# Adding the second array of expert results by accumulating DMAs from GpSimd's queue

### Which function is being tuned?

```python
w = jnp.zeros((T, E)).at[jnp.arange(T)[:, None], top_idx].add(top_scores)   # two experts per token
combined = jnp.einsum('teh,te->th', eo * 0.1, w)
shared = (gelu(xf @ sw_up + sb_up) @ sw_down + sb_down) * 0.1
out = (shared + combined).reshape(b, s, h)
out = out / (jnp.max(jnp.abs(out), axis=-1, keepdims=True) + 1e-06)
...
x = x + gb * out
```

### Which lines change?

The second array is no longer loaded into SBUF, and VectorE no longer adds it. Instead GpSimd, once the first array's chunk has landed in `acc`, issues a DMA that reads the second array's chunk from DRAM and adds it onto `acc` in SBUF. Each such DMA moves 256 KB, in rows of 512 bytes. Three are issued ahead of the loop, and each pass of the loop issues the one for three chunks ahead before it waits for its own sum. One semaphore for each chunk, counted by the DMA, takes the place of the semaphore that VectorE's addition raised.

```diff
@@ -417,7 +417,6 @@
-        second = qk[:, 0:NT * D].rearrange("p (n d) -> p n d", n=NT)
@@ -543,7 +542,7 @@
-        summed = sem("summed")
+        summed = [sem(f"summed{c}") for c in range(NC)]
@@ -716,7 +715,6 @@
             for c in range(NC):
                 sp.dma_start(acc[:, 4 * c:4 * c + 4, :], res[:, 0, 4 * c:4 * c + 4, :]).then_inc(results_loaded[c], 16)
-                sp.dma_start(second[:, 4 * c:4 * c + 4, :], res[:, 1, 4 * c:4 * c + 4, :]).then_inc(results_loaded[c], 16)
@@ -906,8 +904,19 @@
             pool.wait_ge(gate_scaled, 1)
+            res = result_dram.rearrange("(r n p) d -> p r n d", r=2, p=P)
+
+            def add_second(c):
+                pool.wait_ge(results_loaded[c], 16)
+                pool.dma_start(acc[:, 4 * c:4 * c + 4, :], res[:, 1, 4 * c:4 * c + 4, :], accum_op=ALU.add)\
+                    .then_inc(summed[c], 16)
+
+            for c in range(3):
+                add_second(c)
             for m in range(NC):
-                pool.wait_ge(summed, m + 1)
+                if m + 3 < NC:
+                    add_second(m + 3)
+                pool.wait_ge(summed[m], 16)
                 pool.tensor_tensor(fin[:, m, :, :], acc[:, 4 * m:4 * m + 4, :],
                                    gate_tenth[:, m // 2:m // 2 + 1, :].broadcast_to([P, 4, D]), ALU.mult)\
                     .then_inc(gated, 1)
@@ -1692,10 +1701,7 @@
                 if m < NC:
                     cc = m % 2
-                    dve.wait_ge(results_loaded[m], 32)
-                    sums = acc[:, 4 * m:4 * m + 4, :]
-                    dve.tensor_tensor(sums, sums, second[:, 4 * m:4 * m + 4, :], ALU.add).then_inc(summed, 1)
-                    dve.wait_ge(summed, m + 1)
+                    dve.wait_ge(summed[m], 16)
                     dve.tensor_reduce(amax[:, cc, :], acc[:, 4 * m:4 * m + 4, :], AX.X, ALU.max,
                                       apply_absolute_value=True).then_inc(fin_step, 1)
```

### What does the profiler show before the change?

The page is one execution under the profiler, slowest core; times in us unless marked ns, Lnnn a source line. Parts: engine busy times, 40 slices in busy tenths (PEclk is TensorE's granted clock), DMA queues, the critical chain, the costliest instruction groups (busy, mean ns, idle before and its releaser), DMA issues.

```text
span 945.0 us, 17781 instructions
## 1 busy us (share of the span) xinstructions
PE 800.1 (85%) x5518; PEld 473.2 (50%) x5518; DVE 559.4 (59%) x1237; ACT 476.6 (50%) x978; POOL 405.6 (43%) x492
## 2 busy tenths in 40 slices
PE   4649999998999996999998999887999099999920
PEld 4413444443444543444454444233777089999920
DVE  3269877677877884877785877029502024444428
ACT  0300666665675572766664676654542055555500
POOL 2200252212335243343336352220477648888863
PEclk9955899899999997999998999897997599999975
DMA  5161422543001311010311000033014225455536
GB/s 103 47 167 49 125 70 69 158 127 110 20 18 36 119 36 54 2 36 19 119 52 52 2 2 1 2 106 96 29 51 122 81 46 76 63 70 67 67 85 182
DMA packets 76992, 64.61 MB, mean 68 GB/s; under 512 B 11193, under 2 KB 72130, under 8 KB 74482
## 3 DMA queue, kind: packets, MB, share of 16 engines
q1 hardware_dynamic: 57010, 51.94, 19.2%
q0 software_dynamic: 13280, 8.48, 6.6%
q10 hardware_dynamic: 6624, 3.21, 1.4%
HBM read 36.87 MB, written 27.15 MB: 68 GB/s over the span
## 4 chain that ended last, share of the span: by engine, by line
PE 70%; issue 8%; DVE 7%; ACT 6%; DMA 5%; POOL 2%; SPq 1%; ACTq 1%; POOLq 0%; DVEq 0%
PE bank L1205 15%; PE bank L1138 12%; PE bank L1189 10%; PE bank L1355 7%; PE bank L1338 7%; ACT probs L970 4%; PE bank L1275 3%; PE bank L1283 3%; DMA QK<-qk_parts 3%; PE bank L1141 2%; DVE rowmax L1461 2%; PE bank L1215 1%; PE bank L1320 1%; PE bank L1113 1%; PE bank L1330 1%
## 5 line engine op out<-in xcount | busy, mean ns | idle before, releaser
L1461 DVE TENSOR_REDUCE rowmax<-bank 128x1 f32<-128x512 f32 (+3 forms) x608 | 363.0, 654 | 124.2 <-PE bank L1141 86.2
L970 ACT ACTIVATE probs<-bank 128x512 f32<-128x512 f32 (+1 forms) x608 | 301.3, 593 | 142.2 <-PE bank L1189 140.7
L1138 PE MATMUL bank<-QK 72*128 72x512 bf16 (+3 forms) x768 | 230.9, 352 | 17.3 <-DMA QK<-qk_parts 17.3
L1189 PE MATMUL bank<-QK 75*128 75x512 bf16 (+3 forms) x768 | 211.7, 339 | 18.5 <-ACT probs L970 10.9
L1205 PE MATMUL bank<-probs,vg 128*32 128x512 f32 (+3 forms) x1536 | 156.3, 525 | 1.1 <-POOL probs L845 1.1
L845 POOL TENSOR_SCALAR_AFFINE_SELECT probs<-probs 128x512 f32<-128x512 f32 x128 | 80.3, 638 | 164.9 <-ACT probs L970 155.0
L898 POOL DMA_INDIRECT routed_results<-QK x78 | 121.8, 1561 | 38.0 <-issue 37.7
L1138 PEld LDWEIGHTS bank<-QK 72*128 72x128 bf16 x768 | 74.3, 101 | 125.2 <-issue 54.4
L1189 PEld LDWEIGHTS bank<-QK 75*128 75x128 bf16 x768 | 72.0, 100 | 99.3 <-ACT probs L970 58.7
L1141 PE MATMUL bank<-maskb,identb 128*128 128x128 bf16 x512 | 105.1, 233 | 0.0
L808 POOL TENSOR_SCALAR gparts<-gmax 128x32 bf16<-128x32 f32 x16 | 4.7, 295 | 186.9 <-DVE gmax L1468 186.9
(11 more groups left out here) (186 smaller groups left out, 747.3 us busy)
## 6 DMA issues: line engine op xcount, KB each, us to landing
QK<-qk_parts SPq DMA_DIRECT2D x96, 192.0 KB
qk_parts<-parts SPq DMA_DIRECT2D x16, 384.0 KB, 2.6
routed_rows<-empty_row SPq DMA_DIRECT2D x13, 390.0 KB, 4.8
QK<-routed_rows SPq DMA_DIRECT2D x39, 130.0 KB, 2.3
QK<-in_up_w SPq DMA_DIRECT2D x1, 2048.0 KB, 9.5
v_all<-in_down_w SPq DMA_DIRECT2D x8, 256.0 KB, 7.4
routed_results<-y_all ACTq DMA_DIRECT2D x8, 256.0 KB, 2.3
y_all<-routed_results SPq DMA_DIRECT2D x8, 256.0 KB, 4.6
```

What stands on the lines that cost most here:

```text
L970: act.activation(pr4[:, u % PR, h:h + pack(w), 0:w], exp_bank[XBANK[nx][0]][:, 0:w * pack(w)].rearrange("p (h t) -> p h t", h=pack(w)), AC ...
L1138: m = mm(bank[:, w * n:w * n + w], QS4[0:KA, q % NG, h0 + n, P * i:P * i + P], KS4[0:KA, q % NG, h0 + n, c0:c0 + w], start=True, stop=not ...
L1189: m = mm(exp_bank[bank][:, w * n:w * n + w], KS4[0:KB, q, h + n, P * j:P * j + P], QS4[0:KB, q, h + n, t0:t0 + w], start=True, stop=True)
L1461: dve.tensor_reduce(rowmax[:, q % 2, h0:h0 + nh, i, c0 // CH], row_bank[RBANK[NR * (q % NG) + f][0]][:, 0:w * nh].rearrange("p (h s) -> p ...
```

### What were the times without the change?

| | |
|---|---|
| time, median of 3 runs | 940.95 us (940.06 to 942.98) |
| the profiled execution's own time | 946.81 us |
| its span in the profile | 945.0 us |
| TensorE busy | 800.1 us (85%) |
| VectorE busy | 559.4 us (59%) |
| ScalarE busy | 476.6 us (50%) |
| GpSimd busy | 405.6 us (43%) |
| mean DMA rate | 68 GB/s |

### What was predicted before the run?

GpSimd's issues and products were taken to set most of the final stage's pace: 925.5 + 4 x 3.2 + 2 x 2.45 + 1.3 + 1.1 = 945.6 against 942.3 before. Predicted 944.5 us, range 939.5 to 955.

### Faster or slower?

New time over old: 1.0095, so slower.

The changed kernel takes 948.72 us (947.35 to 952.40, 8 runs) against 940.50 us before (936.25 to 945.67, 8 runs): ratio 1.0095, 95% interval 1.0064 to 1.0125. It is 8.2 us slower.

A forecast was written before the change was run, and what follows sets the result against it.

The forecast's parts named there:

- That no gain would come and some us be lost: Final stage after the expert loop: 945.6 us against 942.3 before, 3.3 us lost; chance of slower 0.57.
- The landing of the first accumulate, 4.5 us, so that the first sum would be 3.3 us late: Chunk 0 of the final stage: accumulate lands 4.5 us after issue, sum stands at 921.1 instead of 917.8.
- run ahead of VectorE: SyncE's loads in the final stage: half of them go, but by then they already run ahead of VectorE.
- Four issues of 1.9 us ahead of the first product: GpSimd before its first product: four DMA issues of 1.9 us, first scaling at 925.5, 4.1 us later than before.
- A period of 3.2 us on GpSimd, hidden or not by VectorE's 2.45: Per chunk: GpSimd 1.9 + 1.3 = 3.2 us in four chunks, against 3.07 before; last chunks at VectorE's 2.45.
- The transfers, 2.4 us a chunk: Accumulating DMAs: 512 packets of 75 ns each need about 2.4 us a chunk beside the loads, no faster.
- The way to the faster side: An issue costs only 1 us, sums arrive at 920.3, VectorE's 2.45 holds throughout: 938.5 us; chance of faster 0.07.

### Why was the prediction right in direction and short in size?

The main cause of the 8.2 us: VectorE, freed from the addition, was held up beside GpSimd's products for about 12 us, and the first sum came 7 us later than before. Against this stands the shorter period that the change did bring. With GpSimd's product moved to VectorE, so that the hold-up went, and five of the eight loads left out, so that the first sum was 3.5 us late instead of 7.1, the kernel took as long as before (ratio 1.0000, 0.9971 to 1.0028).

The account, in the stretch from the issue of the last result scatter to the end, which grew from 34.4 to 45.2 us in the two traces, is this. VectorE's first row maximum, which waits for the first sum, starts 14.3 us after that issue instead of 7.2: 7.1 us lost. Three groups of VectorE's instructions beside GpSimd's work (two tensor_scalars of 0.62 and 5.18 us where 0.17 is usual, and four scalings of 8.10 where 1.14 is) are stretched by 0.45 + 5.01 + 6.96 = 12.4 us. What is left, 10.8 - 7.1 - 12.4 = -8.7 us, is the gain; the period of VectorE, 1.91 us per chunk instead of 3.07, gives 7 x 1.16 = 8.1 of it. Of the 1.16, 0.69 are the addition, and 0.44 are the small tensor_scalar, which ran beside a product of GpSimd before and no longer does.

- *That no gain would come and some us be lost* held: 948.72 us lie inside the range of 939.5 to 955. But the loss was put at about 3.5 us and is 8.2. From the last scatter's issue to the end of the last scaling the forecast has 945.6 - 910.6 = 35.0 us and the trace 42.5. Of these 7.5 us, 5.9 lie in one place: between the start of GpSimd's first product and VectorE's first scaling there are 7.2 us, where the forecast had 1.3, the product alone.
- *The landing of the first accumulate, 4.5 us, so that the first sum would be 3.3 us late:* mis-sized; it was 8.1 us and the sum 7.1 us late. Two other runs with all eight loads and the same accumulates landed in 6.8 and 7.2 us. The forecast left out the loads still in the DMA engines: 1.04 MB of them were still to be moved when GpSimd's first issue ended. With only three loads ahead, the landing was 4.4 us, nearly the figure forecast. The statement that the loads "run ahead of VectorE" was true and missed this: they run ahead of the accumulate too. The Trainium skill's page DMA: Bandwidth & Descriptors (section Queues, rings and completion order) says that a DMA engine takes turns between the queues that have work. The trace after differs at first: the first issue ended at 908.5, and from 909.2 to 911.0 GpSimd's queue moved nothing beside 1047 packets of the loads. From 911.0 on both queues moved packets, which agrees.
- *Four issues of 1.9 us ahead of the first product:* an issue takes 1.33 us, not 1.9; four took 5.3, and then GpSimd waited 2.84 us for the sum. The first product started 14.4 us after the last scatter's issue, against 924.2 - 910.6 = 13.6 in the forecast, which is close by two errors against each other.
- *A period of 3.2 us on GpSimd, hidden or not by VectorE's 2.45:* this is the step that failed. GpSimd's work was less than forecast, about 2.55 us a chunk: its eight products and last four issues took 15.1 us and were done at 930.44, 15.7 us before the end. But the forecast let VectorE work beside it at full speed. VectorE did 9 instructions in those 15.2 us, and the scalings of seven chunks were still ahead of it at 930.5. Moving the product to VectorE removed the long stretches (the scalings 0.35 us each, with accumulates flowing at 181 GB/s), and making each product wait for VectorE's reciprocal left the scalings at 1.14 us for four and no tensor_scalar above 0.83. With nothing but issues on GpSimd, the small tensor_scalar took 0.46 us at most in two runs. With products alone, four back to back at the end of the run that copied instead of adding, it took 1.67 us, and four scalings 3.43. So it is GpSimd's arithmetic without a break that holds VectorE up, not the transfers and not the issues alone. VectorE's 2.45 us a chunk was mis-sized as well: alone it needed 1.91.
- *The transfers, 2.4 us a chunk:* mis-sized. Accumulates nearly alone in the DMA engines ran at 181 GB/s, 1.45 us for 256 KB. The time did not hang on it.
- *The way to the faster side* needed an issue of 1 us and the first sum at 920.3, 9.7 us after the last scatter's issue. The issue came near it with 1.33 us, the sum with 14.3 did not. Copying in place of adding, with issues of 0.78 us, still took 946.98 us; its first sum stood 12.9 us after the last scatter's issue.

The profile before held the sign of it. The line of the small tensor_scalar, in the trace before:

```profile
918.53 0.69 DVE L1702 TENSOR_SCALAR amax<-amax 128x4 f32<-128x4 f32 x1
```

On 4 elements a partition it took 0.69 us and ended at 919.22; GpSimd's product of the same chunk ran from 917.93 to 919.19, and the two ended together. Without GpSimd beside it the instruction takes 0.17 us. Before the change this cost half a microsecond per chunk, since VectorE's addition released GpSimd's products one at a time: GpSimd was idle for 17.7 us in eight waits for it. The DMA in place of the addition took that pacing away, with four sums under way before GpSimd's first product.

The Trainium skill's page SBUF — State Buffer (section Who interferes with whom) states that VectorE shares one pair of SBUF ports with GpSimd, that an instruction of VectorE with two SBUF inputs contends with a GpSimd instruction that reads SBUF, and that tensor_reduce on trn2 does not. The traces agree: the scaling, with two inputs, is stretched, and the maximum, 0.65 us alone, takes 0.69 at 915.25, beside GpSimd's first product. The small tensor_scalar has one input from a tile and is stretched by the largest factor, from 0.17 to 5.18 us; by which way it is held, no run here shows. The same section says that a DMA does not contend with an engine; the run with the product on VectorE agrees, with its 1.14 us for four scalings.

What stays open: only the run with both edits is clear of the changed kernel in time, so the price of each cause by itself rests on one trace each. How the issues between the products add to the hold-up was not tried: with issues of 0.78 us instead of 1.33 the longest stretch was 4.40 us instead of 8.10. Leaving out five loads shortened the stretch by 3.8 us in the profiled execution but not the measured time (ratio 1.0101, 1.0041 to 1.0160, in 4 runs). Why GpSimd's queue got no share of the DMA engines for 1.8 us was not tried by itself.

### What carries over to other kernels?

Ask of a removed instruction what it had been pacing: here VectorE's addition, 0.69 us a chunk, also released GpSimd's products one at a time, and without it GpSimd ran back to back and VectorE was held up beside it. An instruction in the trace that takes longer than its size explains and ends together with one on the other engine is a sign of this, and a busy engine can be one that stands still: count instructions per stretch. A DMA that must come early can stand behind transfers that were queued ahead of it, here for 2.4 to 3.7 us, so price its landing with those.

### What did the runs show of the hardware that was not expected?

- GpSimd's back-to-back products and issues stretched a tensor_scalar on 128x4 elements from 0.17 to 5.18 us, and to 7.35 us where five of the eight loads were left out; GpSimd's issues alone, back to back beside VectorE, left it at 0.46 us or less in two runs.
- An accumulating DMA of 256 KB in rows of 512 bytes takes GpSimd 1.33 us to issue, a copying one 0.78 us; issued indirectly, 128 rows took 1.56 us. The issue doesn't grow with the number of rows alone.
- Accumulates into SBUF flowed at 181 GB/s (with the product on VectorE, from 914.5 to 922), the plain loads at 289 (in the trace after, from 909.2 to 911.0).
- A first accumulate issued behind loads moved no packet until 2.5 us after its issue had ended; with three loads only, whose packets were through by then, it took about 0.7 us.
